# State-space stage of a fused layer: sums over states by accumulating transposes, half of the drives by TensorE

### What is the reference?

```python
x_e, z = split(x @ W_in)
xc = silu(conv1d_causal(x_e, conv_w, width=4) + conv_b)
x_dbl = xc @ W_x                       # 64 columns for delta, 16 for B, 16 for C
delta = softplus(x_dbl[..., :64] @ W_dt + b_dt)
deltaA = exp(delta[..., None] * A)     # l, channel, state
deltaB_x = delta[..., None] * Bmat[:, :, None, :] * xc[..., None]
H[t] = deltaA[t] * H[t-1] + deltaB_x[t]
y = einsum('bldn,bln->bld', H, Cmat) + xc * D
out = (y * silu(z)) @ W_out
```

### What was edited?

The sum over states is no longer a matmul with the identity as the stationary operand, but two transposes of the product (a 128 x 128 half each) that accumulate in PSUM; the sum comes out with tokens on the partitions. ScalarE copies it to SBUF, TensorE turns it back, and VectorE gates it, now with the intermediate in PSUM. For even states the drive is a product on TensorE: dx of the block turned (tokens on the partitions) is the stationary operand, a diagonal matrix of B over the tokens the moving one. GpSimd makes a second copy of dx for this, ScalarE makes the 16 diagonals of a quarter. Odd states keep the drive on VectorE, with one buffer instead of three. z has one PSUM bank instead of two, and the softplus rest has one operation less on VectorE, one more on ScalarE, and comes every second slot instead of every third. x_dbl has one buffer.

```diff
-            BC = sb("BC_rows", [P, 2, 2, N, QT])
+            NB = N // 2
+            C_rows = sb("C_rows", [P, 2, N, QT])
+            B_rows = sb("B_rows", [P, 2, NB, QT])
+            diagB = sb("diag_B", [P, 2, NB, TQ, P])
+            BT = sb("B_turned", [P, TQ, N])
+            dxs = sb("dx_channels", [P, QT])
+            dxT = sb("dx_turned", [P, TQ, P])
...
-            bank_z = [ps(f"bank_z{i}", [P, D]) for i in range(2)]
+            bank_z = ps("bank_z", [P, D])
             bankY = [ps(f"bankY{i}", [P, D]) for i in range(2)]
 
 
-            NX = 3
-            bank_dx = [ps(f"bank_dx{i}", [P, 2, QT]) for i in range(2)]
-            dx, bx = bank_dx[0][:, 0, :], [bank_dx[(i + 1) // 2][:, (i + 1) % 2, :] for i in range(NX)]
+            bank_dx = ps("bank_dx", [P, 2, QT])
+            dx, bx = bank_dx[:, 0, :], bank_dx[:, 1, :]
+            bank_bx = [ps(f"bank_bx{i}", [P, D]) for i in range(2)]
...
-            TANH_Z, GATE_Z, TANH_X, GATE_X = 13, 14, 17, 19
-            XDBL, XCP, D0, DUNIT, LOG, SUM = 76, 84, 86, 3, 117, 123
-
-            OUT = {6 + 36 * t + 4 * j: (t, j) for t in range(TQ) for j in range(JD)}
-            ADD_OUT = {39: 0, 76: 1}
+            TANH_Z, GATE_Z, TANH_X, GATE_X = 9, 11, 17, 19
+            XDBL, XCP, D0, DUNIT, LOG, SUM = 76, 84, 86, 2, 113, 117
+            B_TURN, B_COPY, B_DIAG = 87, 90, 91
+            DX, DX_TURN, DX_COPY, AHEAD = 8, 10, 14, 4
+
+            OUT = {12 + 36 * t + 4 * j: (t, j) for t in range(TQ) for j in range(JD)}
+            ADD_OUT = {44: 0, 81: 1}
+            Y_EVAC, Y_BACK, GATE_Y = 5, 6, 9
...
+                        if q == 0 and T == N * (JD - 1) + DX:
+                            make_dx(0)
+
+                    def make_dx(J):
+                        q, j = divmod(J, JD)
+                        if q < NQ:
+                            if j in (0, JD // 2):
+                                pl.wait_ge(dl_ok, 2 * q + 1 + (j > 0))
+                            pl.wait_ge(dxt_mm, J)
+                            pl.tensor_tensor(dxs[:, :], delta[:, q % 2, j, :], xc[:, q % 2, j, :],
+                                             ALU.mult).then_inc(dxs_ok, 1)
...
-                            pe.wait_ge(zg, U + 1)
-                        mm = pe.matmul(cols((bank_x, bank_z[w])[z]), Win[:, w, z, k, :],
+                            pe.wait_ge(zg, U + 2)
...
+                        if T == B_TURN:
+                            pe.wait_ge(bc_cp, 2 * q + 2)
+                            for i in range(TQ):
+                                mm = pe.transpose(bank_x[:, i * P:i * P + R + 2 * N], xdbl[:, i * P:(i + 1) * P],
+                                                  ident[0:R + 2 * N, 0:R + 2 * N])
+                            mm.then_inc(bt_mm, 1)
+                        if q == 0 and T >= N * (JD - 1):
+                            ahead(-1, T - N * (JD - 1))
+
+                    def ahead(J, n):
+
+                        if n % 2 == 0 and n + AHEAD < N:
+                            if J >= 0:
+                                drive(J, n + AHEAD)
+                        elif n % 2 == 0:
+                            drive(J + 1, n + AHEAD - N)
+                        if n == DX_TURN and J + 1 < JD * NQ:
+                            pe.wait_ge(dxs_ok, J + 2)
+                            pe.wait_ge(yo, J + 2)
+                            for i in range(TQ):
+                                mm = pe.transpose(bankY[(J + 1) % 2][:, i * P:(i + 1) * P], dxs[:, i * P:(i + 1) * P],
+                                                  ident[:, :])
+                            mm.then_inc(dxt_mm, 1)
+
+                    def drive(J, n):
+                        q, j = divmod(J, JD)
+                        if q == NQ:
+                            return
+                        if n == 0:
+                            pe.wait_ge(dxt_cp, J + 1)
+                            if j == 0:
+                                pe.wait_ge(db_ok, NB * TQ * (q + 1))
+                        i = N * J + n
+                        if i >= AHEAD:
+                            pe.wait_ge(sc, NA + i - AHEAD + 1)
+                        for t in range(TQ):
+                            mm = pe.matmul(bank_bx[n // 2 % 2][:, t * P:(t + 1) * P], dxT[:, t, :],
+                                           diagB[:, q % 2, n // 2, t, :], start=(t == 0), stop=(t == TQ - 1))
+                        mm.then_inc(bx_mm, 1)
...
+                    def turn_y(J):
+                        pe.wait_ge(yt_cp, J + 1)
+                        for i in range(TQ):
+                            mm = pe.transpose(bankY[J % 2][:, QT + i * P:QT + (i + 1) * P], yT[:, i, :], ident[:, :])
+                        mm.then_inc(y_bk, 1)
+
                     def step(q, j, n):
                         J = JD * q + j
                         if n == 0:
                             pe.wait_ge(yo, J + 1)
                         pe.wait_ge(hc_ok, 4 + J * N + n + 1)
-                        pe.matmul(bankY[j % 2][:, 0:QT], ident[:, :], hc[:, n % 4, :],
-                                  start=(n == 0), stop=(n == N - 1)).then_inc(y_mm, 1)
+                        for i in range(TQ):
+                            mm = pe.matmul(bankY[j % 2][:, i * P:(i + 1) * P], hc[:, n % 4, i * P:(i + 1) * P],
+                                           ident[:, :], is_transpose=True, start=(n == i == 0),
+                                           stop=(n == N - 1 and i == TQ - 1))
+                        mm.then_inc(y_mm, 1)
+                        ahead(J, n)
+                        if n == Y_BACK and J > 0:
+                            turn_y(J - 1)
...
+                    def one_plus(q, u, k):
+
+                        act.wait_ge(u_ok, JD * q + u + 1)
+                        act.wait_ge(part_ok, JD * q + u)
+                        act.activation(prod[:, u % 2, :], uq(q)[:, u, :], ACT.Identity, bias=1.0).then_inc(w_ok, 1)
+
+                    def copy_dx(J):
+                        if J < JD * NQ:
+                            act.wait_ge(dxt_mm, J + 1)
+                            act.activation(dxT[:, :, :], bankY[J % 2][:, 0:QT].rearrange("p (i d) -> p i d", d=P),
+                                           ACT.Copy).then_inc(dxt_cp, 1)
+
...
+                    def copy_y(J):
+                        act.wait_ge(y_mm, 4 + N * (J + 1))
+                        act.wait_ge(y_bk, J)
+                        act.activation(yT[:, :, :], bankY[J % 2][:, 0:QT].rearrange("p (i d) -> p i d", d=P),
+                                       ACT.Copy).then_inc(yt_cp, 1)
...
+                        if T == B_COPY:
+                            act.wait_ge(bt_mm, q + 1)
+                            if q > 1:
+                                act.wait_ge(bx_mm, NB * JD * (q - 1))
+                            act.activation(BT[:, :, :], bank_x[:, 0:TQ * P].rearrange("p (i c) -> p i c", c=P)[
+                                :, :, R:R + N], ACT.Copy).then_inc(bt_cp, 1)
+                        if B_DIAG <= T < B_DIAG + NB:
+                            m = T - B_DIAG
+                            act.wait_ge(bt_cp, q + 1)
+                            for i in range(TQ):
+                                act.activation(diagB[:, q % 2, m, i, :], ident[:, :], ACT.Copy,
+                                               scale=BT[:, i, 2 * m:2 * m + 1]).then_inc(db_ok, 1)
+                        if q == 0 and T == N * (JD - 1) + DX_COPY:
+                            copy_dx(0)
...
+                        if n == Y_EVAC and i > N:
+                            copy_y(JD * q + j - 1)
+                        if n == DX_COPY:
+                            copy_dx(JD * q + j + 1)
...
-                            dve.wait_ge(u_ok, U + 1)
-                            dve.wait_ge(part_ok, U + 1)
-                            last["rest"] = c.count(dve.tensor_scalar(spc[:, :], uu, 1.0, -1.0, ALU.add, ALU.add))
-                        elif part == 1:
-                            dve.wait_ge(chain, last["rest"])
-                            last["rest"] = c.count(dve.tensor_tensor(spc[:, :], uu, spc[:, :], ALU.subtract))
+                            dve.wait_ge(w_ok, U + 1)
+                            last["rest"] = c.count(dve.scalar_tensor_tensor(prod[:, u % 2, :], prod[:, u % 2, :], 1.0, uu,
+                                                                            ALU.subtract, ALU.subtract))
                         else:
                             dve.wait_ge(chain, last["rest"])
-                            dve.tensor_tensor(dl, dl, spc[:, :], ALU.add).then_inc(part_ok, 1)
+                            dve.tensor_tensor(dl, dl, prod[:, u % 2, :], ALU.subtract).then_inc(part_ok, 1)
...
                     def drive(q, j, n):
+                        if n == 1:
+                            dve.wait_ge(chain, last["dx"])
                         i = (JD * q + j) * N + n
-                        if n == 0:
```

(104 more changed lines are left out.)

### What did one profiled run look like?

How to read it: one execution, slowest core, us unless ns; L and a number is a source line. 1 busy time by engine, 2 the same in 40 slices (tenths; PEclk the granted TensorE clock), 3 DMA queues, 4 the chain that set the end, 5 groups by cost and what they waited for, 6 DMA issues and landing times. The chain is left out here.

```text
span 1923.8 us, 26956 instructions
## 1 busy us (share of the span) xinstructions
PE 1676.8 (87%) x7634; PEld 1267.9 (66%) x7634; DVE 1394.5 (72%) x2431; ACT 1079.7 (56%) x1945; POOL 525.6 (27%) x696
## 2 busy tenths in 40 slices
PE   6799999999999986598799798888745999999991
PEld 4488888888888864365376365444344888888881
DVE  4254655546555452499999999999944999999983
ACT  3644444444444434566566666654414888888871
POOL 0200000000000003288688688677612000000003
PEclk9999999999999987799799799889956999999996
DMA  5000011000110004411210210200082355362104
GB/s 202 22 30 31 30 48 41 30 30 30 47 52 21 1 1 125 132 55 53 69 53 19 106 45 23 89 1 1 0 290 77 120 197 200 122 244 77 33 17 142
DMA packets 84032, 139.72 MB, mean 73 GB/s; under 512 B 8112, under 2 KB 41024, under 8 KB 83952
## 3 DMA queue, kind: packets, MB, share of 16 engines
q1 hardware_dynamic: 78496, 121.27, 18.6%
q0 software_dynamic: 5456, 17.54, 2.8%
HBM read 227.27 MB, written 18.48 MB: 128 GB/s over the span
## 5 line engine op out<-in xcount | busy, mean ns | idle before, releaser
L877 POOL TENSOR_TENSOR state_C<-state,BC_rows 128x256 f32<-128x256 f32 x512 | 391.5, 765 | 166.4 <-DVE state L1159 156.2
L958 PE MATMUL bankY<-state_C,ident 128*128 128x256 f32 x1024 | 360.1, 450 | 86.8 <-POOL state_C L877 84.5
L1159 DVE TENSOR_TENSOR_SCAN state<-dA,bank_dx 128x256 f32<-128x256 f32 x512 | 345.6, 675 | 13.5 <-DVE bank_dx L1117 8.6
L958 PEld LDWEIGHTS bankY<-state_C,ident 128*128 128x128 f32 x1024 | 184.5, 208 | 242.0 <-POOL state_C L877 200.8
L1045 ACT ACTIVATE dA<-delta,channel_params 128x252 f32<-128x252 f32 x512 | 248.2, 501 | 131.4 <-DVE state L1159 129.1
L642 DVE TENSOR_REDUCE neg_max<-bankS 128x1 f32<-128x512 f32 x128 | 88.3, 691 | 216.9 <-PE bankS L507 211.6
L1117 DVE TENSOR_TENSOR bank_dx<-bank_dx,BC_rows 128x256 f32<-128x256 f32 x512 | 211.1, 413 | 1.1
L246 PE MATMUL bankJ<-Wv_HL,ctxT_HL 128*128 128x512 f32 x768 | 193.2, 402 | 1.5 <-DVE ctxT_HL L259 1.5
L246 PE MATMUL bankJ<-ctxT_HL,Wk_HL 128*128 128x512 f32 x768 | 192.0, 399 | 0.0
L850 POOL DMA_DIRECT2D channel_params<-in_L_attn_A_log x1 | 0.9, 911 | 642.3 <-POOLq L126 642.3
L246 PEld LDWEIGHTS bankJ<-Wv_HL,ctxT_HL 128*128 128x128 f32 x768 | 143.6, 192 | 30.8 <-issue 1.9
(11 more groups left out here) (207 smaller groups left out, 2803.4 us busy)
## 6 DMA issues: line engine op xcount, KB each, us to landing
Ve<-in_L_ffn_V SPq DMA_DIRECT2D x25, 2048.0 KB
We<-in_L_ffn_W SPq DMA_DIRECT2D x25, 2048.0 KB
Woe<-in_L_ffn_W_out SPq DMA_DIRECT2D x25, 2048.0 KB
ctx_rows<-in_ctx SPq DMA_DIRECT2D x16, 1024.0 KB, 6.0
Win<-in_L_attn_W_in SPq DMA_DIRECT2D x64, 256.0 KB, 3.1
BC_rows<-bc_scratch SPq DMA_DIRECT2D x16, 1024.0 KB, 10.8
slot_rows_scratch<-zeros SPq DMA_DIRECT2D x16, 368.0 KB
slot_rows<-slot_rows_scratch SPq DMA_DIRECT2D x23, 256.0 KB, 2.8
```

Source lines behind the costliest of these rows:

```text
L877: pl.tensor_tensor(hc[:, n % 4, :], hs[:, n % 4, :], BC[:, q % 2, 1, n, :], ALU.mult).then_inc(hc_ok, 1)
L958: pe.matmul(bankY[j % 2][:, 0:QT], ident[:, :], hc[:, n % 4, :], start=(n == 0), stop=(n == N - 1)).then_inc(y_mm, 1)
L1159: dve.tensor_tensor_scan(hs[:, n % 4, :], dA[:, i % NA, :], bx[i % NX], 0.0, ALU.mult, ALU.add).then_inc(sc, 1)
```

### How fast was the old version?

| | before |
| --- | --- |
| median of 3 runs | 1923.28 us (1921.34 to 1924.83) |
| profiled execution, its own time | 1925.69 us |
| span of the profile | 1923.8 us |
| granted TensorE clock, mean | 0.927 |
| TensorE matmuls, busy | 1676.8 us (87%) |
| VectorE, busy | 1394.5 us (72%) |
| ScalarE, busy | 1079.7 us (56%) |
| GpSimd, busy | 525.6 us (27%) |
| scans: first and last start | 813.1 and 1388.8 us |

### What happened to the run time?

Run time went up by 2.4%.

The kernel with the change takes 1969.91 us (median of 4 runs, 1967.51 to 1970.05), against 1922.77 us for the kernel before. The ratio is 1.0243, with a 95% interval from 1.0227 to 1.026: 47 us slower. The time lies above the predicted range.

The account below looks back on a forecast made before the run. The prediction took VectorE to bound the state-space stage. Its terms, -10 (last quarter) + 5 - 4 (beside projections) - 8 (softplus) + 3 (z bank, tail), summed to -14 us, so 1909 us, range 1880 to 1938.

Parts of the forecast that it names:

- VectorE as the bound of the stage: State-space stage: VectorE sets the pace, busy 49.9 us of 50 in the last quarter, 0.91 us a state.
- 82 us of drives and 8 us of softplus: VectorE: 256 drives of 0.32 us and one short operation of 32 softplus rests go; most not expected to arrive.
- an odd drive wait for the end of the scan before it: Shared drive buffer: a pair of states takes 1.66 us instead of 1.82, some 10 us saved in the last quarter.
- TensorE's work per state grow from 0.43 us to 0.52 to 0.6: Beside projections and convolution: two transposes and, averaged, two 128-column instructions a state, at 0.13 to 0.15 us each.
- 5 us lost in two quarters and 4 us gained in the third: Scans beside next quarter's projections: nothing gained in two quarters (5 us lost), 4 us gained in the one without output products.
- 8 us gained where softplus runs: Stretches with softplus: 8 us gained in all, where ScalarE takes 64 small diagonals and a faster cadence.
- 3 us for the tail and the single bank: Single z bank and longer tail of the last sum: together cost about 3 us.
- Its way to a slower kernel: Two quarters' stretches: even scans wait for drives behind TensorE's projections, 0.2 us a state, 28 us, 1937 us; chance slower 0.24.

### Why was the prediction wrong?

The main cause of the measured outcome, 47 us slower, is the tanh of z by ScalarE, placed four slots earlier. A slot is one place in the fixed order that every engine follows, and each slot of projections alternates with one step of the scans. The change gives z one PSUM bank instead of two, and moves the tanh from slot 13 to slot 9, counted from the start of a block's projection, so that the bank is free in time, while the last z product stays in slot 7. Put alone into the kernel before, with both banks kept, that move of tanh and gate made it 1964.8 us instead of 1922.9, and brought a wait of ScalarE for z of 73.5 us in 24 places (69.3 us in the kernel with the change, none before). In the changed kernel, with the z products up to two slots earlier and the tanh one slot later, the wait fell to 4.2 us and the time from 1969.9 to 1927.3 us.

Why two slots are not enough: slots are the same numbers on every engine but not the same moments. There are three dA buffers, so ScalarE runs up to three states ahead of the scans, and reaches slot 9 when about the scan of state 5 is done. TensorE reaches its slot 7 only after the sum of state 6, which comes after the scan and GpSimd's product of that state. In the trace of the changed kernel ScalarE stood 2.92 us at one such place, made the tanh at 1167.26, then dA at 1167.85, and the scan, which needed that dA, started at 1168.43, after 2.44 us in which VectorE was idle. The Trainium skill, "PSUM — Partial Sum Buffer", section "Engine vs sequencer instructions", says that the queue of ScalarE is strictly first in, first out; the trace agrees, as dA with its inputs ready came only 0.59 us after the start of the late tanh. A part of the waits is hidden, as the lead of three buffers lets one expect: in the kernel before with the early tanh, 73.5 us of waits cost 42 us.

The prediction, point by point:

- It took VectorE as the bound of the stage, with 82 us of drives and 8 us of softplus taken from it. VectorE's busy time fell by 61 us. It bounded the stage before; in the changed kernel it does not beside the projections, busy 37.6 us of 50 where it was 49.1.
- It let an odd drive wait for the end of the scan before it, so that a pair of states takes 1.66 us instead of 1.82. Measured 1.63 us. In the last quarter this was to gain 10 us and gained 6.4. The gate there now waits once a block for the sum that is turned back (3.4 us in 8 places), and scans wait 2.1 us for dA and drives.
- It let TensorE's work per state grow from 0.43 us to 0.52 to 0.6. That was mis-sized. In the timeline of the changed kernel the product behind the four drive instructions of a pair of states starts 0.44 us after them (1166.18 and 1166.62), and the drives start 0.22 us after the two transposes (1165.96), so a state costs 0.44 us, about as before. The 0.13 to 0.15 us it was sized from are means over all the short instructions of two rows; in the trace of the kernel before, about three in four of these start 0.11 us after the one before them.
- Beside the projections of the next quarter it expected 5 us lost in two quarters and 4 us gained in the third. This is the step that failed: 47.8 us were lost there, 15.4 to 16.6 in each quarter, also in the one without output products, where TensorE has least to do. With the new handling of z alone in the kernel before, the same stretches lost 39.7 us. The single bank of z was seen, and priced with the longer tail at 3 us in all; the tanh that moved with it, and ScalarE's dA behind that tanh, were left out of the sum.
- It expected 8 us gained where softplus runs; blocks 6 and 7 gained 3.7 us. It allowed 3 us for the tail and the single bank; the tail cost 1.2 us. The fill ahead of the first scan, 5.8 us, had no term: softplus ends 3.3 us later (the first of its two last additions to delta starts at 812.9 us, before at 809.6), and dx has to be turned and copied before the first drive (the copy starts at 816.6 us).
- Its way to a slower kernel was that even scans are held up by drives queued behind saturated projections, 1937 us. The total of scans that wait for those drives is 3.7 us. The direction was right and the mechanism was not: what was held up behind the projections was ScalarE.

With the z wait taken away from both kernels, 1927.3 us with the new sums, drives and softplus stand against 1917.5 without them. So with the wait for z gone this design is still 9.8 us behind, and the time is lost beside the projections (10.5 us between the starts of the scans) and ahead of the first scan (5.6 us). The trace of that kernel shows VectorE waiting 29.8 us for the turned sums, a chain over ScalarE's copy and TensorE's second transpose that the old sum did not have, and ScalarE waiting 29.1 us, in 17 places, for TensorE to turn dx: the same kind of wait as the one for z. Seven of those places lie in the last quarter, which gained, so not every such wait costs time. That one or both of these waits eat the saved drives is an argument from the trace and was not tried alone. Nor was z tried in the two halves of one bank. The Trainium skill, "PSUM — Partial Sum Buffer", section "PSUM bank collisions raise a hardware error", says that two engines may not use one bank at once in the same 32 partitions, whatever the columns; no run here shows it.

### What carries over to other kernels?

When a change takes a buffer away, look for the consumer that was moved forward to free the rest in time, and ask what stands behind it in its engine's fixed order: here a 0.4 us tanh, four slots earlier, held up the Exp that every scan needs, and cost 42 us alone. A slot number is not a time: count how many steps the consuming engine runs ahead of the scans and the producing engine behind them, and leave that distance plus the work in between. In the changed kernel ScalarE waited 69.3 us with the tanh two slots behind the last z product, 32.9 us with four and 4.2 us with five. Here VectorE, TensorE and GpSimd were all less busy in the same window while the span grew; that is a reason to open the view of waits, which named this handshake in one row.

### What was unexpected on the chip?

At a granted clock of 1.00 (1165 to 1168 us of the changed kernel), transposes of 128 x 128 in fp32, with a new stationary tile each, follow one another at 0.11 us (two in 0.22 us, from 1165.96 to the drives at 1166.18), and products with 128 moving columns at the same 0.11 us per instruction (four in 0.44 us, from 1166.18 to 1166.62). The Trainium skill, "TensorE: Matmul & The Clock Gate", section "Part 4: PE-mode transpose", gives about 275 ns for one 128 x 128 bf16 transpose in a kernel. Here the mean length in the profile is 310 ns, with ends that are modelled, so length and spacing differ by almost three times.

The kernel before gained 6.6 us, ratio 0.9966 (0.9953 to 0.9978), with one z bank less, the z products in pairs (slots 4, 4, 5, 5), the tanh in slot 10 and the gate in slot 11. Which of these gains the time was not tried.
